# Graph-network kernel on one core: the maxima loop of VectorE turned by one scan, and ScalarE emptying the gather ring eight turns ahead

## The chip, the cores and the metric

One core of one Trainium2 chip runs the whole program in one launch. The metric is the device time of that launch in microseconds (us); lower is better. The kernel before takes 5715.32 us (median of 3 runs, 5713.85 to 5719.56).

## The reference, cut to what matters

Four graph layers run on 3125 nodes with 16 features and 103125 edges, which come sorted by their target node `dst`. Each layer's result is added to the nodes and normalised. The change lies in the first half of the fourth layer, the maximum over the edges of a node:

```python
def _L3_gnn_ref(feat, efeat, W_msg, b_msg, W_attn, b_attn, src, dst):
    ...
    w_m = (efeat @ W_msg + b_msg).reshape(E, in_f, -1)
    w_a = (efeat @ W_attn + b_attn).reshape(E, in_f, -1)
    h_src = feat[src][:, :, None]
    e1 = w_m * h_src
    e2 = w_a * h_src
    seg_max = jax.ops.segment_max(e2, dst, num_segments=N)
    ex = jnp.exp(e2 - seg_max[dst])
    denom = jax.ops.segment_sum(ex, dst, num_segments=N)
    attn = ex / denom[dst]
    ft = jax.ops.segment_sum(e1 * attn, dst, num_segments=N)
    return ft.sum(axis=1)
```

For each edge, 16 x 16 products `e2` are formed; `seg_max` is their maximum over all edges of one target node.

## The kernel before, in words

**Tiles.** 125 edges make a column, three columns a group, 275 groups hold all edges. A turn is 15 columns (5 groups), and there are 55 turns. Since an end of a node tile can fall inside a group, a schedule in SBUF (`sched`) lists 300 steps, and each step names a group and a tile of 125 nodes. An engine reads those numbers into registers by a register load (`groups_of`, `tiles_of`, both through line 384).

**Rows of the source nodes.** Layer four needs `feat[src]` for every edge, as rows in `rows_of`. In each turn the last group's rows come from a one-hot matmul, all of them in a pass of their own ahead of the maxima (the M pass, from 3150 to 3281 us: TensorE line 1754, VectorE lines 1394 to 1412). The other four groups come by gathers: GpSimd issues three indirect DMAs per group (line 629, 125 rows each) into a ring that holds one turn. ScalarE empties a part of the ring as it lands (`empty_part`: copy the three columns to `rows_of`, then copy the next turn's indices to `stage`, which lets GpSimd gather that part for the next turn). The copies are recorded on line 690. The copy to `rows_of` raises the semaphore `l3_rows`, on which the products of VectorE wait.

**The maxima pass** (pass A, from 3294 to 4412 us), for each step `s`:

- TensorE: transposes of the products of step s+1 (line 1783), transposes back of the maxima of step s (line 1792), the weights of step s+3 (line 1775), and `a_sum` of step s-1 (line 1800), which picks each node's last edge.
- VectorE: `a_scan`, two running maxima along the edges of the step (line 1457); `a_product` of step s+2 (lines 1448, 1449); `a_add` of step s-2 into the node table (line 1463).
- ScalarE: `maxima(s)`: distances (line 870) and their one-hots (line 874), then the carry, the last column of the scan that the next group starts from, and the copy of the transposed maxima out of PSUM (both line 690).
- SyncE loads the penalties and features of a step.

Scan s+1 waits for the transposes of step s+1 and for the carry of scan s. The transposes of step s+1 wait for scan s, because their bank is single.

**What orders the work.** Each engine runs its own instructions in the order of its code; semaphores tie them together. VectorE's loop (line 1478) has two steps per trip. What stands between the last vector instruction of a trip and the first of the next is called the joint here: the loop's count and branch and two register loads, of four group numbers and of two tile numbers. ScalarE's loop (line 885) has two turns per trip, ten steps; before each of the first four steps of a turn it empties one part of the ring, for the turn that follows the one in work. Only turn 0 is emptied ahead of the loop. The last 30 steps have nothing to empty.

Of the kernel before, what the change touches and what calls it, by code (L numbers as in the profile page):

```python
# [12 lines left out]
DVE, PE, ACTE, SP = mybir.EngineType.DVE, mybir.EngineType.PE, mybir.EngineType.Activation, mybir.EngineType.SP  # L13
# [10 lines left out]
PARTS = 5  # L24
SLOTS = PARTS * G
TURNS = C // SLOTS
# [7 lines left out]
STEPS = GROUPS + T  # L34
# [16 lines left out]
TBW = TB * P  # L51
NB = T // TB
EXTRA = STEPS - GROUPS
ATT_PIECES = 25
PIECE = C * F // TURNS
KW = 6 * F + 3
# [96 lines left out]
def build(nc, x, src_pc, dst_pc, dst_next_pc, src_flat, dst_flat, dst_prev_flat, group_ends, ef_pc, efT, type_pc,  # L153
          weight_pc, W1, b1, W2, b2, Ws, WaT, VT, wcompT, l2w, slw, Wmsg, bmsg, Wattn, battn, out):
    ctx = ExitStack()
    with ctx:
        def sb(name, shape, dt=FP32):
            return ctx.enter_context(nc.sbuf_tensor(name, shape, dt))
# [26 lines left out]
        src_i = sb("src_i", [P, C + SLOTS], I32)  # L185
# [140 lines left out]
        def ev(name):  # L326
            if name not in names:
                names[name] = sem(name)
            return names[name]
# [52 lines left out]
        def scheduled(engine, first, n, greatest, schedule=sched):  # L382

            return nc.values_load_multi_w_load_instructions(
                schedule[0:1, ds(first, n)], engines=(engine,), min_val=0, max_val=greatest,
                skip_runtime_bounds_check_because="the schedule is clamped when it is computed")[1]

        def groups_of(engine, step, n):
            return scheduled(engine, step, n, GROUPS - 1)

        def tiles_of(engine, step, n):
            return scheduled(engine, step + STEPS, n, T)
# [209 lines left out]
        def _(pool):  # L602
# [12 lines left out]
            pool.wait_ge(ev("relf_ready"), 1)  # L615
            with pool.Fori(0, ATT_PIECES) as it:
                pool.wait_ge(c_made, it * 2 + 2)
                some = ef_sb[:, ds(it * (C // ATT_PIECES), C // ATT_PIECES), :]
                nc.gpsimd.tensor_tensor(some, some, a_rows[:, 1:2, :].to_broadcast([P, C // ATT_PIECES, F]), ALU.mult).then_inc(ev("att_product"), 1)

# [68 lines left out]
        def _(act):  # L689
# [12 lines left out]
            def empty_part(it, part, idx):  # L702

                act.wait_ge(s_gathered[part], it * (16 * G) + 16 * G)
                c, col = part * G, it * SLOTS + part * G
                copy(rows_of[:, ds(col, G), :], ring[:, c:c + G, 0:F]).then_inc(l3_rows, 1 + (part == PARTS - 2))
                copy(stage[:, c:c + G], idx[:, ds(col + SLOTS, G)]).then_inc(s_part[part], 1)
# [127 lines left out]
            with act.Fori(0, BLOCKS // 4) as it:  # L835
                for u in range(4):
                    for j, g in enumerate(groups_of(ACTE, it * (4 * PARTS) + u * PARTS, PARTS)):
                        s = it * (4 * PARTS) + (u * PARTS + j)
# [25 lines left out]
            def maxima(s, par):  # L864

                g = groups_of(ACTE, s, 1)[0]
                A_se.wait(act, s)
                for k in range(G):
                    one = ds(s * G + k, 1)
                    ins = nc.scalar.activation(distance_a[:, k, :], iota[0:P, 0:P], ACT.Abs, scale=-1.0, bias=step_dst[:, one, 1:2].rearrange("p a b -> p (a b)"))  # L870
                ins.then_inc(ev("A_dist"), 1)
                act.wait_ge(ev("A_dist"), s + 1)
                A_sc.wait(act, s - 1)
                A_se.on(nc.scalar.activation(SE[par], distance_a, ACT.Relu, scale=-1.0, bias=one_col[:]))
                A_scan.wait(act, s + 1)
                copy(carry[:, :, ds(g + 1, 1)], run_max[par][:, :, GE - 1:GE]).then_inc(ev("A_carry"), 1)
                act.wait_ge(ev("A_trb"), s + 1)
                copy(run_maxT[par][:, 0:2, :], bank[0:P, 4, :].rearrange("p (g w) -> p g w", g=2))
                A_copy.on(copy(run_maxT[par][:, 2, :], bank[0:P, 5, 0:FF]))
# [2 lines left out]
            stage_first(src_i)  # L882
            for part in range(PARTS - 1):
                empty_part(0, part, src_i)
            with act.Fori(0, (TURNS - 1) // 2) as it:
                for half in range(2):
                    for part in range(PARTS):
                        step = half * PARTS + part
                        if part < PARTS - 1:
                            empty_part(it * 2 + (half + 1), part, src_i)  # L890
                        maxima(it * (2 * PARTS) + step, step % 2)
            act.sem_inc(l3_rows, EXTRA)
            with act.Fori((TURNS - 1) * PARTS // 2, STEPS // 2) as it:
                for par in range(2):
                    maxima(it * 2 + par, par)

            nc.scalar.activation(warm[:], pcol[0:P, :], ACT.Exp, scale=0.0)
            with act.Fori(0, STEPS // B_SLOTS) as it:
                for sl in range(B_SLOTS):
                    s = it * B_SLOTS + sl  # L900
# [13 lines left out]
        def _(dve):  # L914
# [344 lines left out]
            def next_onehots(it):  # L1259
                for slot in range(2):  # L1260
                    dve.wait_ge(c_out[slot], it * 16 + 16)
                    dst_onehots(it * 2 + (slot + 2), slot)

            with dve.Fori(0, BLOCKS // 2 - 1 - ATT_PIECES) as it:
                next_onehots(it)
            with dve.Fori(0, ATT_PIECES) as it:
                next_onehots(it + (BLOCKS // 2 - 1 - ATT_PIECES))
                dve.wait_ge(ev("att_product"), it + 1)
# [175 lines left out]
            def a_product(s, sl, g):  # L1444
                dve.wait_ge(l3_rows, s + 1)
                A_w.wait(dve, s + 1)
                xs = rows_of[:, ds(g * G, G), :].unsqueeze(3)
                v.tensor_tensor(e2[sl][:, 0:2, :].rearrange("p g (i o) -> p g i o", i=F), bank[0:P, 0, :].rearrange("p (g i o) -> p g i o", g=2, i=F), xs[:, 0:2].to_broadcast([P, 2, F, F]), ALU.mult)
                A_e2.on(v.tensor_tensor(e2[sl][:, 2, :].rearrange("p (i o) -> p i o", i=F), bank[0:P, 1, 0:FF].rearrange("p (i o) -> p i o", i=F), xs[:, 2].to_broadcast([P, F, F]), ALU.mult))

            def a_scan(s, sl, row_count, g):
                if not (isinstance(s, int) and s == 0):
                    dve.wait_ge(ev("A_carry"), s)
                dve.wait_ge(ev(f"A_pen{sl}"), row_count)
                dve.wait_ge(ev("A_tr"), s + 1)
                for half in range(2):
                    ins = v.tensor_tensor_scan(run_max[sl][:, half, :], rows[sl], bank[:, 2 + half, 0:GE], carry[:, half, ds(g, 1)], ALU.add, ALU.max)  # L1457
                A_scan.on(ins)

            def a_add(s, sl, t):  # L1460
                A_add.wait(dve, s)
                A_sc.wait(dve, s + 1)
                A_add.on(v.tensor_tensor(Macc[:, ds(t, 1), :], bank[0:P, 6 + sl, 0:FF].unsqueeze(1), Macc[:, ds(t, 1), :], ALU.add))

            def a_step(s, sl, row_count, g, g_ahead=None, t_behind=None):

                a_scan(s, sl, row_count, g)
                if g_ahead is not None:
                    a_product(s + 2, sl, g_ahead)
                if t_behind is not None:  # L1470
                    a_add(s - 2, sl, t_behind)

            groups = groups_of(DVE, 0, 4)
            for s in range(2):
                a_product(s, s, groups[s])
            for s in range(2):
                a_step(s, s, 16, groups[s], groups[s + 2])
            with dve.Fori(0, STEPS // 2 - 2) as it:
                groups, tiles = groups_of(DVE, it * 2 + 2, 4), tiles_of(DVE, it * 2, 2)
                for sl in range(2):  # L1480
                    a_step(it * 2 + (sl + 2), sl, it * 16 + 32, groups[sl], groups[sl + 2], tiles[sl])
            groups, tiles = groups_of(DVE, STEPS - 2, 2), tiles_of(DVE, STEPS - 4, 4)
            for sl in range(2):
                a_step(STEPS - 2 + sl, sl, 16 * (STEPS // 2), groups[sl], None, tiles[sl])
            for sl in range(2):
                a_add(STEPS - 2 + sl, sl, tiles[sl + 2])
            A_add.wait(dve, STEPS)

            do(v.tensor_copy(M16[0], Macc))
# [34 lines left out]
            groups, n = groups_of(DVE, 0, B_SLOTS), B_SLOTS  # L1524
# [5 lines left out]
            with dve.Fori(0, STEPS // n - 2) as it:  # L1530
                groups, tiles = groups_of(DVE, it * n + n, n), tiles_of(DVE, it * n, n)
                for j in range(n):
                    s = it * n + (j + n)
# [4 lines left out]
            groups, tiles = groups_of(DVE, STEPS - n, n), tiles_of(DVE, STEPS - 2 * n, 2 * n)  # L1538
            for j in range(n):
                s = STEPS - n + j  # L1540
# [363 lines left out]
```

## Time and profile before

| | us |
|---|---|
| median of 3 runs | 5715.32 |
| the profiled execution, its time | 5724.02 |
| the profiled execution, its span | 5721.9 |
| TensorE busy in the span | 4415.7 (77%) |
| VectorE busy | 4318.5 (75%) |
| ScalarE busy | 2936.8 (51%) |
| GpSimd busy | 3207.5 (56%) |
| M pass | 3150 to 3281 |
| pass A, first scan to last scan | 3293.83 to 4412.5 |
| second pass of the layer (pass B) | 4435 to 5640 |

The shares of the whole span mix five passes with different limits. What this change is worth is read from pass A alone: its timeline on VectorE, the rows of its register loads, and the rows of the gathers. The chain of waits that the page follows back from the end reaches only to 4434.60 us, the start of pass B, and says nothing of pass A.

### The profile page before, as it was taken

To read this page: it belongs to the slowest core of one execution; us is meant where nothing else is said; L and a number is where in the kernel's file an instruction comes from. 1 tells how busy PE (TensorE), PEld (TensorE's weight loads), DVE (VectorE), ACT (ScalarE), POOL (GpSimd) and SP (SyncE) were. 2 spreads that over 40 slices of the span, in tenths; PEclk is the share of its full clock that TensorE was granted. 3 is DMA by queue.
4 is the path that set the end of the run, shared out by engine and by line. 5 is a ranking of instruction groups with operands and counts; after the bars stand their busy time and mean duration, and the time that the engine had idled before them with its cause. 6 is when DMAs were issued, how large, how long until landed. Compare 5 with 4: busy or idle time off the path is not lost. (4 is left out here: it accounts for less than half of the span.)

```text
span 5721.9 us, 126440 instructions
## 1 busy us (share of the span) xinstructions
PE 4415.7 (77%) x29811; PEld 3179.5 (56%) x29812; DVE 4318.5 (75%) x7320; ACT 2936.8 (51%) x6356; POOL 3207.5 (56%) x2486
## 2 busy tenths in 40 slices
PE   1258876777658888857886688888887999999994
PEld 0246654565536666636664666777666455555552
DVE  4856653555469999966664788888888899999998
ACT  1446643566423333316663067777776555555552
POOL 0157763666557776727774277777770444444442
PEclk8589996888769888869997899999999999999997
DMA  3433332444423333323342133443442222222220
GB/s 115 165 73 88 93 88 58 116 115 117 115 61 79 79 79 80 82 59 78 89 93 73 42 77 77 77 77 78 77 76 59 67 66 65 66 66 66 65 65 25
DMA packets 386172, 455.76 MB, mean 80 GB/s; under 512 B 150616, under 2 KB 318314, under 8 KB 386001
## 3 DMA queue, kind: packets, MB, share of 16 engines
q1 hardware_dynamic: 315926, 435.08, 27.2%
q0 software_dynamic: 68640, 19.90, 5.2%
q8 instruction: 25, 0.41, 0.0%
q10 hardware_dynamic: 1560, 0.18, 0.0%
q14 instruction: 21, 0.17, 0.0%
HBM read 400.43 MB, written 52.05 MB: 79 GB/s over the span
## 5 line engine op out<-in xcount | busy, mean ns | idle before, releaser
L644 POOL DMA_INDIRECT work<-table,work x990 | 1210.3, 1223 | 686.0 <-issue 370.3
L1681 PE MATMUL bank<-msplit,work 125*128 125x208 bf16 x8910 | 1029.1, 270 | 104.6 <-DVE wide L1016 39.8
L629 POOL DMA_INDIRECT ring<-table,stage x660 | 798.1, 1209 | 407.7 <-issue 267.8
L1681 PEld LDWEIGHTS bank<-msplit,work 125*128 125x128 bf16 x8910 | 814.9, 104 | 158.8 <-ACT work L725 40.3
L666 POOL DMA_INDIRECT wide<-x_table,wide x495 | 611.4, 1235 | 321.1 <-issue 136.4
L690 ACT ACTIVATE wide<-wide 125x240 f32 (+2 forms) x715 | 313.1, 447 | 814.3 <-DVE wide L1039 371.6
L1457 DVE TENSOR_TENSOR_SCAN work<-work,carry,bank 128x375 f32<-128x375 f32 x600 | 563.0, 981 | 197.4 <-issue 141.5
L686 POOL TENSOR_TENSOR work<-work 125x768 f32<-125x768 f32 x200 | 364.4, 1822 | 595.6 <-ACT work L902 595.6
L1691 PE MATMUL bank<-wide 125*128 x2700 | 409.2, 199 | 345.0 <-issue 253.4
L1016 DVE TENSOR_TENSOR wide<-bank,work 125x416 f32<-125x416 f32 (+1 forms) x825 | 444.5, 543 | 276.5 <-PE bank L1681 270.0
L1691 PEld LDWEIGHTS bank<-wide 125*128 125x128 bf16 x2700 | 261.5, 99 | 589.7 <-issue 522.0
L1851 PE MATMUL bank<-work 125*125 125x512 f32 x1200 | 549.4, 594 | 0.0
L721 ACT ACTIVATE work<-work,lows 125x1125 bf16<-125x1125 bf16 x330 | 388.3, 1225 | 135.8 <-DMA work<-key_dram 126.2
L1800 PE MATMUL bank<-work 125*125 125x256 f32 x1800 | 439.0, 378 | 0.0
L1021 DVE TENSOR_REDUCE work<-wide 125x32 f32<-125x416 f32 (+1 forms) x825 | 425.5, 532 | 0.0
L1623 PE MATMUL bank<-work,wide 90*128 90x256 bf16 x2475 | 380.3, 299 | 33.6 <-DVE wide L1123 32.4
L1783 PE MATMUL bank<-ident,work 125*128 125x125 f32 x1800 | 251.5, 276 | 198.5 <-DVE work L1457 197.2
L690 ACT ACTIVATE work<-bank 125x512 f32<-125x512 f32 x600 | 261.9, 489 | 258.4 <-PE bank L1792 258.4
L1510 DVE TENSOR_TENSOR work<-bank,wide 125x1536 f32<-125x1536 f32 x200 | 350.6, 1753 | 55.9 <-issue 51.7
L725 ACT ACTIVATE work<-work,one_col 125x1125 bf16<-125x1125 bf16 x330 | 388.7, 1226 | 5.4
L1783 PEld LDWEIGHTS bank<-ident,work 125*128 125x128 f32 x1800 | 190.4, 143 | 298.4 <-issue 296.7
L902 ACT ACTIVATE work<-work 125x768 f32<-125x768 f32 x200 | 168.8, 844 | 364.7 <-DVE work L1517 364.7
(259 smaller groups left out, 8544.9 us busy)
## 6 DMA issues: line engine op xcount, KB each, us to landing
wide<-S_dram SPq DMA_DIRECT2D x240, 480.0 KB, 3.5
work<-pen_dram SPq DMA_DIRECT2D x300, 187.5 KB
work<-key_dram SPq DMA_DIRECT2D x165, 281.2 KB, 3.9
work<-in_dst_flat SPq DMA_DIRECT2D x200, 183.1 KB
work<-ef_parts SPq DMA_DIRECT2D x500, 72.5 KB
S_dram<-work SPq DMA_DIRECT2D x60, 480.0 KB, 2.5
wide<-rel_dram SPq DMA_DIRECT2D x55, 468.8 KB
ef_parts<-wide SPq DMA_DIRECT2D x330, 58.6 KB
```

The costliest lines, as they stand in the source:

```text
L629: pool.indirect_dma_start(out=ring[:, k, 0:width], out_offset=None, in_=source, in_offset=bass.IndirectOffsetOnAxis(ap=stage[:, k:k + 1].b ...
L644: pool.indirect_dma_start(out=tring[par][:, NT + k, :], out_offset=None, in_=source, in_offset=bass.IndirectOffsetOnAxis(ap=tstage[par][:, ...
L666: pool.indirect_dma_start(out=tring1[par][:, NT1 + k, :], out_offset=None, in_=x_table, in_offset=bass.IndirectOffsetOnAxis(ap=tstage1[par ...
L690: copy = lambda o, i: nc.scalar.activation(o, i, ACT.Copy)
L1016: v.tensor_tensor(picked[j][:, 0:n_of], source, mask[par][:, 2 * j:2 * j + n_of, :].unsqueeze(2).to_broadcast([P, n_of, F, TH]), ALU.mult) ...
L1021: ins = v.tensor_reduce(tring[par][:, 2 * j:2 * j + n_of, :], picked[j][:, 0:n_of], X, ALU.add)
L1457: ins = v.tensor_tensor_scan(run_max[sl][:, half, :], rows[sl], bank[:, 2 + half, 0:GE], carry[:, half, ds(g, 1)], ALU.add, ALU.max)
L1681: ins = mm(bank[:, j % 4, c * 256:c * 256 + UW], oh[par][:, m, (2 * j + c) * P:(2 * j + c) * P + 128], parts[:, q, m, :, :].rearrange("p f ...
L1691: ins = mm(acc[:, ds(tile * AW, 3 * F)], Sb[slot][0:P, j * G + k, :], V[:, ds(group * G + k, 1), :, :].rearrange("p c q f -> p (c q f)"), ...
L1783: ins = nc.tensor.transpose(bank[:, 2 + half, k * P:(k + 1) * P], e2[sl][:, k, half * 128:(half + 1) * 128], idn)
L1800: ins = mm(bank[0:P, 6 + sl, 0:FF], SE[sl][:, k, :], run_maxT[sl][:, k, :], start=(k == 0), stop=(k == G - 1))
L1851: ins = mm(bank[0:P, 5 + sl, :], SB[sl][:, k, :], EP[sl][:, k, :, :].rearrange("p i w -> p (i w)"), start=(k == 0), stop=(k == G - 1))
```

## The change

Two edits, both in pass A. VectorE's loop is turned: the scan of step 2 moves ahead of the loop, and a trip now is product, add, scan, product, add, scan, so the joint follows a scan and precedes a product. The order of the vector instructions themselves stays as it was. The first register load of a trip now brings three group numbers instead of four; the second still brings two tile numbers. ScalarE now empties turns 1 to 8 ahead of its maxima, in a loop of its own, and then stays nine turns ahead of the turn in work, where it was one ahead; its last loop, with nothing to empty, has 70 steps instead of 30.

```diff
+AHEAD = 8
...
             for part in range(PARTS - 1):
                 empty_part(0, part, src_i)
-            with act.Fori(0, (TURNS - 1) // 2) as it:
+            with act.Fori(0, AHEAD) as it:
+                for part in range(PARTS - 1):
+                    empty_part(it + 1, part, src_i)
+            with act.Fori(0, (TURNS - 1 - AHEAD) // 2) as it:
                 for half in range(2):
                     for part in range(PARTS):
                         step = half * PARTS + part
                         if part < PARTS - 1:
-                            empty_part(it * 2 + (half + 1), part, src_i)
+                            empty_part(it * 2 + (half + 1 + AHEAD), part, src_i)
                         maxima(it * (2 * PARTS) + step, step % 2)
             act.sem_inc(l3_rows, EXTRA)
-            with act.Fori((TURNS - 1) * PARTS // 2, STEPS // 2) as it:
+            with act.Fori((TURNS - 1 - AHEAD) * PARTS // 2, STEPS // 2) as it:
...
             for s in range(2):
-                a_step(s, s, 16, groups[s], groups[s + 2])
+                a_scan(s, s, 16, groups[s])
+                a_product(s + 2, s, groups[s + 2])
+            a_scan(2, 0, 32, groups[2])
             with dve.Fori(0, STEPS // 2 - 2) as it:
-                groups, tiles = groups_of(DVE, it * 2 + 2, 4), tiles_of(DVE, it * 2, 2)
-                for sl in range(2):
-                    a_step(it * 2 + (sl + 2), sl, it * 16 + 32, groups[sl], groups[sl + 2], tiles[sl])
+                groups, tiles = groups_of(DVE, it * 2 + 3, 3), tiles_of(DVE, it * 2, 2)
+                for j in range(2):
+                    a_product(it * 2 + (j + 4), j, groups[j + 1])
+                    a_add(it * 2 + j, j, tiles[j])
+                    a_scan(it * 2 + (j + 3), 1 - j, it * 16 + 16 * (j + 2), groups[j])
...
```

**VectorE, the joint of its maxima loop.** Before, the loop starts with its two register loads and then goes straight to the scan (printed here as SCALAR_TENSOR_TENSOR; L1457 is the scan):

```order
L1478 UNCONDITIONAL_BRANCH
L1478 ISA
L384 TENSOR_LOAD sched
L384 ISA
L384 TENSOR_LOAD sched
L1454 ISA [waits A_carry]
L1455 REGISTER_ALU [waits A_pen0]
L1457 ISA [waits A_tr]
L1457 SCALAR_TENSOR_TENSOR work<-work,carry,bank 128x375
```

The scan is the first vector instruction behind the loads.

Before, a trip ends with the add, the shortest instruction of the three kinds, and the count and the branch:

```order
L1449 TENSOR_TENSOR work<-bank,wide 125x256
L1463 ISA [waits A_sc,A_add]
L1463 TENSOR_TENSOR wide<-bank,wide 125x256
L1478 REGISTER_ALU
L1478 COMPARE_AND_BRANCH
```

The add is the last vector instruction ahead of the loads.

Now the loop starts with the loads and goes to the product (L1452 and L1453 are the lines 1448 and 1449 of before, L385 is 384, L1476 is 1478):

```order
L1476 UNCONDITIONAL_BRANCH
L1476 ISA
L385 TENSOR_LOAD sched
L385 ISA
L385 TENSOR_LOAD sched
L1449 REGISTER_ALU
L104 REGISTER_ALU [waits l3_rows]
L1452 ISA [waits A_w]
L1452 TENSOR_TENSOR work<-bank,wide 125x512
```

The product has taken the scan's place behind the loads.

And a trip ends with the two halves of a scan (L1461 is 1457 of before):

```order
L1461 ISA [waits A_tr,A_pen0]
L1461 SCALAR_TENSOR_TENSOR work<-work,carry,bank 128x375
L1461 ISA
L1461 SCALAR_TENSOR_TENSOR work<-work,carry,bank 128x375
L1476 REGISTER_ALU
L1476 COMPARE_AND_BRANCH
```

The loads have moved from between an add and a scan to between a scan and a product; no vector instruction has changed its place among the others.

**ScalarE, the start of the pass.** Before, after turn 0 is emptied, the loop empties one part of turn 1 and goes on to the distances of step 0 (L870):

```order
L885 UNCONDITIONAL_BRANCH
L885 ISA
L690 ISA [waits gathered0]
L690 ACTIVATE wide<-ring 125x48
L690 ISA
L690 ACTIVATE stage<-src_i 125x3
L384 ISA
L384 TENSOR_LOAD sched
L103 REGISTER_ALU
L870 ISA [waits A_se]
```

One part of one turn stood between turn 0 and step 0.

Now a loop (L886) of eight trips stands ahead; of a trip's four parts the last is shown, and behind it the start of the main loop (L889; L691 is 690 of before):

```order
L691 ISA [waits gathered3]
L691 ACTIVATE wide<-ring 125x48
L691 ISA
L691 ACTIVATE stage<-src_i 125x3
L886 REGISTER_ALU
L886 COMPARE_AND_BRANCH
L889 UNCONDITIONAL_BRANCH
L889 ISA
L691 ISA [waits gathered0]
L691 ACTIVATE wide<-ring 125x48
```

The waits for the gathers of turns 1 to 8, and of the first part of turn 9, now stand ahead of everything that ScalarE does in pass A.

## Rows read from the trace of the kernel before

**Rows 1.** Busy time by stretch (us from the span's start); PEclk is TensorE's granted clock.

```profile
core 0: us, PE busy (x) PEld busy (x) DVE busy (x) ACT busy (x) POOL busy (x), PEclk, DMA share, GB/s
3150.00:3281.00 131.00, 94.63 (x990) 90.80 (x990) 103.55 (x148) 2.67 (x13) 32.78 (x27) 0.92 0.20 43
3281.00:3294.00 13.00, 3.03 (x12) 2.25 (x12) 7.74 (x6) 0.61 (x1) 0.00 (x0) 0.60 0.20 52
...
3600.00:4284.00 684.00, 561.55 (x3831) 478.53 (x3830) 562.81 (x913) 488.81 (x1573) 530.89 (x440) 1.00 0.40 77
```

**Rows 2.** Timeline of VectorE in pass A: start, us, engine, line, instruction [idle before].

```profile
3603.99 1.87 DVE L1457 TENSOR_TENSOR_SCAN work<-work,carry,bank 128x375 f32<-128x375 f32 x2
3605.78 0.67 DVE L1448 TENSOR_TENSOR work<-bank,wide 125x512 f32<-125x512 f32 x1
...
3606.70 0.42 DVE L1463 TENSOR_TENSOR wide<-bank,wide 125x256 f32 x1
3608.09 1.88 DVE L1457 TENSOR_TENSOR_SCAN work<-work,carry,bank 128x375 f32<-128x375 f32 x2 [0.98 <-ACT carry L690]
...
3611.14 1.87 DVE L1457 TENSOR_TENSOR_SCAN work<-work,carry,bank 128x375 f32<-128x375 f32 x2
...
3615.86 1.88 DVE L1457 TENSOR_TENSOR_SCAN work<-work,carry,bank 128x375 f32<-128x375 f32 x2 [1.61 <-issue]
```

**Rows 3.** Line 1457, the scans: VectorE's idle time before them, by releaser, and times.

```profile
  issue: 141.5, 94
  ACT carry L690: 54.0, 55
```

**Rows 4.** Register loads of VectorE, min/median/max ns: two joints of pass A, pass B.

```profile
L384 DVEq TENSOR_LOAD <-sched x2: 359/444/528, 3606.7 to 3607.2; - x2
...
L384 DVEq TENSOR_LOAD <-sched x2: 547/760/972, 3613.9 to 3615.0; - x2
...
L384 DVEq TENSOR_LOAD <-sched x196: 737/745/762, 4451.1 to 5616.5; - x196
```

**Rows 5.** Timeline of TensorE in pass A: `a_sum` ahead of a short and a long joint.

```profile
3604.64 1.46 PE L1800 MATMUL bank<-work 125*125 125x256 f32 x6
...
3611.78 1.46 PE L1800 MATMUL bank<-work 125*125 125x256 f32 x6
```

**Rows 6.** Timeline of GpSimd: gathers in the M pass, and the first in pass A.

```profile
3153.76 1.21 POOL L629 DMA_INDIRECT ring<-table,stage  x1 [73.52 <-issue]
...
3175.09 1.21 POOL L629 DMA_INDIRECT ring<-table,stage  x1 [0.30 <-issue]
...
3193.25 1.21 POOL L629 DMA_INDIRECT ring<-table,stage  x1 [0.30 <-issue]
3300.65 1.21 POOL L629 DMA_INDIRECT ring<-table,stage  x1 [106.18 <-ACT stage L690]
```

**Rows 7.** Line 629, 633 gathers, 3290 to 4290 us: GpSimd's idle time by releaser.

```profile
  issue: 187.0, 601
  ACT stage L690: 139.3, 32
```

**Rows 8.** Timeline of ScalarE: emptying a part, the first carry, one step.

```profile
3177.94 0.24 ACT L690 ACTIVATE wide<-ring 125x48 f32 x1 [4.50 <-DMA ring<-table,stage]
...
3295.84 0.21 ACT L690 ACTIVATE carry<-work 128x2 f32 x1 [14.19 <-DVE work L1457]
...
3605.27 0.24 ACT L690 ACTIVATE wide<-ring 125x48 f32 x1
...
3607.01 0.19 ACT L690 ACTIVATE carry<-work 128x2 f32 x1
```

**Rows 9.** Timeline of VectorE: the scan of step 229 and that of step 299.

```profile
4149.74 1.87 DVE L1457 TENSOR_TENSOR_SCAN work<-work,carry,bank 128x375 f32<-128x375 f32 x2
...
4410.64 1.88 DVE L1457 TENSOR_TENSOR_SCAN work<-work,carry,bank 128x375 f32<-128x375 f32 x2 [0.90 <-PE bank L1783]
```

**Rows 10.** Line 1398, VectorE's one-hots in the M pass, min/median/max ns.

```profile
L1398 DVE TENSOR_SCALAR wide<-wide,lows x22: 692/705/967, 3160.7 to 3267.3; 125x1875 bf16<-125x1875 bf16 x22
```

More of the change, by code:

```diff
@@ L1463, in a_add @@
                 A_add.on(v.tensor_tensor(Macc[:, ds(t, 1), :], bank[0:P, 6 + sl, 0:FF].unsqueeze(1), Macc[:, ds(t, 1), :], ALU.add))
[L1465 to L1471, printed above, removed]
             groups = groups_of(DVE, 0, 4)
@@ L1476, in _ @@
             for s in range(2):
-                a_step(s, s, 16, groups[s], groups[s + 2])
+                a_scan(s, s, 16, groups[s])
+                a_product(s + 2, s, groups[s + 2])
+            a_scan(2, 0, 32, groups[2])
             with dve.Fori(0, STEPS // 2 - 2) as it:
-                groups, tiles = groups_of(DVE, it * 2 + 2, 4), tiles_of(DVE, it * 2, 2)
-                for sl in range(2):
-                    a_step(it * 2 + (sl + 2), sl, it * 16 + 32, groups[sl], groups[sl + 2], tiles[sl])
[L1482 to L1486, printed above, removed]
+                groups, tiles = groups_of(DVE, it * 2 + 3, 3), tiles_of(DVE, it * 2, 2)
[3 more added lines that the diff above has]
+                    a_scan(it * 2 + (j + 3), 1 - j, it * 16 + 16 * (j + 2), groups[j])
+            group, tiles = groups_of(DVE, STEPS - 1, 1)[0], tiles_of(DVE, STEPS - 4, 4)
+            a_add(STEPS - 4, 0, tiles[0])
+            a_scan(STEPS - 1, 1, 16 * (STEPS // 2), group)
+            for s in range(1, 4):
+                a_add(STEPS - 4 + s, s % 2, tiles[s])
             A_add.wait(dve, STEPS)
```

## The prediction

> **What bounds the kernel now.** The edit touches pass A alone, so I read that pass, not the shares of the whole span. First the stretches: from 3600 to 4284 us VectorE and TensorE are both busy 82% (562.81 and 561.55 of 684 us), GpSimd 78%, ScalarE 71% [rows 1]. No engine is full, so something between them costs time. The timeline of VectorE shows what. A scan starts at 3603.99, the next at 3608.09, then 3611.14 and 3615.86 [rows 2]: inside a trip of two steps a step takes 3.04 us (3608.09 to 3611.14) with no gap, and ahead of every second scan VectorE is idle, 0.98 and 1.61 us. Over the pass that is 141.5 + 54.0 us before 149 scans, 1.31 us each [rows 3]. The releasers named there ("issue", the carry) are not to be believed: the carry ended at 3607.01 + 0.19 = 3607.20 [rows 8], 0.89 us before the scan that it is said to have released.
>
> What ends the gap is the joint's register loads. The short joint's two loads take 0.359 + 0.528 = 0.887 us, the long one's 0.972 + 0.547 = 1.519 us [rows 4]; the gaps are 0.98 and 1.61, both 0.09 us longer. The long one is four numbers too, every other trip. So four numbers cost 0.36 or 0.97 in turn, two cost 0.53, and three, in pass B, 0.745 every time (737 to 762 ns). A pair of steps therefore takes 2 x 3.04 = 6.08 us plus a mean joint: from scan 229 to scan 299, 4149.74 to 4410.64 [rows 9], 260.9 us for 70 steps, 3.727 a step, 7.45 a pair.
>
> Then the gathers. One turn is 12 gathers, and undisturbed they take 3193.25 - 3175.09 = 18.16 us [rows 6]. Pass A takes 5 x 3.727 = 18.63 us a turn. GpSimd is thus 97% as slow as the pass: it waits for ScalarE 139.3 us [rows 7], of which 106.18 is the one wait for pass A to begin [rows 6], leaving 33 us. A faster pass A will run into the gathers at once.
>
> **The joint, turned.** No vector instruction is added or removed; each of 148 trips loads three numbers for four. The loads are 0.745 + 0.53 = 1.275 us now, against a mean of 1.20 before, so they get 0.07 us dearer; what counts is what lies beside them. VectorE's queue works ahead: at 3606.7 the first load starts while the add still runs (3606.70 + 0.42) [rows 2, 4]. The queue's whole time in a joint: the matmuls of `a_sum`, which the add waits for, end at 3604.64 + 1.46 = 3606.10, and the scan starts at 3608.09, 1.99 us later; in the long joint 3611.78 + 1.46 = 3613.24 to 3615.86, 2.62 us [rows 2, 5]. Less the loads, 1.10 us both times for the add's release, the branch and the scan's own waits. Behind a scan there is no add to release, so I take 1.0 (an estimate). The joint then needs 1.0 + 1.275 = 2.27 us from the scan's start, and the scan covers 3605.78 - 3603.99 = 1.79. **0.48 us stays open per pair.** Bounds: nothing (a queue that starts earlier), 2.27 (one that waits for the scan's end, against which the load beside the add speaks). I take 0.48 since it is worked out from two joints that agree. A pair is then 6.56 us, a step 3.28. The next limit is close below: without a gap the scan would have started at 3606.70 + 0.33 = 3607.03, before the carry's end at 3607.20, so ScalarE would hold a pair at some 6.3 us; without emptying (0.22 us) at 6.1.
>
> The Trainium skill (DMA: Bandwidth & Descriptors, "Latency and other measured facts") gives a register load a floor of about 600 ns. By it two loads are an estimated 1.2 us, 0.40 stays open, and the result is 2.6 us lower; the trace has 0.359 and 0.745, so I keep the rows.
>
> **ScalarE's eight turns.** Added ahead of step 0: the waits for gathers 13 to 108 (turns 1 to 8), and before step 0's own work the first part of turn 9, gather 111. Queued behind them on ScalarE are the distances and the carry of step 0, and behind that carry stands scan 1, and with it every engine. Gather 15 starts at 3175.09, so gather 111 starts at 3175.09 + 8 x 18.16 = 3320.4, ends 1.21 later, and has landed 3177.94 - 3176.30 = 1.64 after that, as gather 15 did [rows 6, 8]. From emptying to carry is 3607.01 - 3605.27 = 1.74: the first carry comes at 3325.0, against 3295.84 now [rows 8]. **The pass starts 29 us later.** The copies themselves (0.24 us and an index copy per part) lie in that wait and cost nothing. GpSimd's 106 us wait and its 33 us of small ones go.
>
> From there to turn 54, ScalarE stands before each part until it is gathered: four of five steps wait for a gather nine turns ahead of their own. At 3.28 us a step the pass would need 16.4 us a turn, so it is held to GpSimd's 18.16. This ends with gather 660, the last part, in step 228. Gather 660 starts 645/12 turns behind gather 15, at 3175.09 + 53.75 x 18.16 = 4151.2; plus 1.21, 1.64 and 1.93 (emptying to the carry's end) it is 4156.0. Only then can scan 229 start, where it starts at 4149.74 today [rows 9]: late 29 at the start, still late 6 here.
>
> Then 70 steps without gathers: 35 pairs x 6.56 = 229.6 us, against 260.9. SyncE's penalty loads, TensorE's order and pass B are as before.
>
> **The sum.** 4156.0 + 229.6 = 4385.6 for the start of scan 299, against 4410.64: **25.0 us less.** That is made against the profiled execution (5724.02 us, span 5721.9; it would be 5699.0). That execution lies 8.7 us over the median of the three runs, 5715.32, from which I take the same 25.0: **5690.3 us.**
>
> **Rivals.**
> 1. *The joint is as open as before* (slower). If the loads show behind the scan as they do behind the add, 1.275 + 0.09 us, a pair is 7.45, a turn 18.6, the gathers hold nothing, and the late start stays: +29, 5744 us. For it: every gap in the trace equals the loads, whatever ran ahead. Against it: the 1.1 us of release, branch and waits is hidden behind product and add already, and the scan is 1.8 us long. It decides from an open joint of 0.48 + 25.0/35 = 1.19 us on. Chance 0.11.
> 2. *The joint is hidden fully.* 35 x 6.08 = 212.8: 41.8 less, 5673.5. ScalarE's chain speaks against most of it. Chance 0.07.
> 3. *The gathers run late or the joint is half open*, the gain is 5 us or so, 5710: a part emptied more than 13.6 us late (nine gathers of the other parts) stops GpSimd, and each us is lost at the end. TensorE could cause it: it has no work from the first transposes to the first carry, its clock was at 0.60 around 3281 to 3294 [rows 1], and at 1.2 GHz a step of some 3.06 us busy (561.55 / 183.5 steps) takes 6.1, more than the gathers' 3.63. A few such steps fit into the 13.6 us. Chance 0.10.
> 4. *VectorE's M pass holds the gathers up.* Its 22 one-hots run 0.705 us each [rows 10]; if no gather could be issued beside them, 15.5 us would be lost: 5706. Gathers 15 to 27 stood beside such instructions at full pace [rows 6]. Chance 0.03. The Trainium skill (SBUF — State Buffer, "SBUF: two separate sides") says that descriptors of GpSimd's DMAs can't be written while VectorE holds the port pair that both share; gathers at 1.51 us in both passes show no such loss here.
> 5. *TensorE stays at 1.2 GHz in the gaps of the gather-bound stretch.* 228 steps at 6.1 instead of 3.73: some 540 us more. It idles 18% there now at a clock of 1.00 [rows 1], and 17% then. Chance 0.01.
> That ScalarE's lead does nothing by itself is no rival but part of the forecast: it moves 108 gathers under the M pass and pays for it with the start.
>
> **How the numbers follow.** The forecast, 5680 to 5702, has 0.68. A measurement of this kernel tells some 0.2%, 11.4 us, from no change, so "faster" ends at 5703.9. Faster: 0.68 + 0.07 + 0.01 of case 4 = 0.76. Slower: case 1 and 5, 0.12. Same: case 3 and the rest of 4, 0.12. The range leaves out the slower cases and most of case 2: 5675 to 5713, holding 0.68 + 0.10 + 0.03 of the cases fully.
>
> **What would show it.** In the changed profile: gathers 18.16 us a turn without a wait from 3154 to 4152 and none over 1 us for ScalarE; first carry near 3325; scan 229 near 4156; then pairs of 6.56 us, with some 0.5 us of idle time before the product (not the scan) of every second step; loads of 0.745 and 0.53 us in every trip. I am wrong if the gap before that product is over 1.19 us, if gaps stay before scans in the last 70 steps, or if ScalarE isn't held by gathers between steps 0 and 228.

## The result and the profile after

The changed kernel takes **5708.93 us** (median of 20 runs, 5701.11 to 5717.83); the kernel before, run beside it, 5720.02 us (20 runs, 5713.85 to 5730.34). The ratio is 0.9981, 95% interval 0.9974 to 0.9987: 11.1 us faster, where 25.0 were forecast. The profiled execution took 5709.57 us, its span is 5707.7, so 14.2 us less than the span of before. Lines moved: 1461, 1452, 1467, 630, 691 and 385 are 1457, 1448, 1463, 629, 690 and 384 of before; pass B's lines kept their numbers.

Pass A first, the pass that the change edits. The scans of steps 0, 1, 229 and 299, in VectorE's timeline of the changed kernel:

```profile
3295.91 1.87 DVE L1461 TENSOR_TENSOR_SCAN work<-work,carry,bank 128x375 f32<-128x375 f32 x2
...
3324.68 1.88 DVE L1461 TENSOR_TENSOR_SCAN work<-work,carry,bank 128x375 f32<-128x375 f32 x2 [25.97 <-ACT carry L691]
...
4155.75 1.87 DVE L1461 TENSOR_TENSOR_SCAN work<-work,carry,bank 128x375 f32<-128x375 f32 x2
...
4385.86 1.88 DVE L1461 TENSOR_TENSOR_SCAN work<-work,carry,bank 128x375 f32<-128x375 f32 x2 [0.76 <-ACT carry L691]
```

Step 0 starts 2.1 us later than before, step 1 waits 25.97 us for the first carry, step 229 comes at 4155.75 and step 299 at 4385.86, where it stood at 4410.64 [rows 9]: 24.8 us earlier. Two trips of the loop in the last 70 steps, same view:

```profile
4270.77 1.88 DVE L1461 TENSOR_TENSOR_SCAN work<-work,carry,bank 128x375 f32<-128x375 f32 x2
4273.02 0.69 DVE L1452 TENSOR_TENSOR work<-bank,wide 125x512 f32<-125x512 f32 x1 [0.37 <-issue]
...
4274.29 1.87 DVE L1461 TENSOR_TENSOR_SCAN work<-work,carry,bank 128x375 f32<-128x375 f32 x2
4276.08 0.67 DVE L1452 TENSOR_TENSOR work<-bank,wide 125x512 f32<-125x512 f32 x1
...
4277.35 1.88 DVE L1461 TENSOR_TENSOR_SCAN work<-work,carry,bank 128x375 f32<-128x375 f32 x2
4279.62 0.69 DVE L1452 TENSOR_TENSOR work<-bank,wide 125x512 f32<-125x512 f32 x1 [0.38 <-issue]
```

A pair takes 6.58 us (4270.77 to 4277.35). The gap has moved from the scan of every second step [rows 2] to the product, 0.37 us where it was 0.98 or 1.61. By the two lines, VectorE's idle time from 3290 to 4388 us, first ahead of the scans (line 1461), then ahead of the products (line 1452):

```profile
  ACT carry L691: 89.4, 50
  issue: 2.1, 13
  PE bank L1783: 0.9, 2
```

```profile
  issue: 56.6, 141
```

The 141.5 us of "issue" before the scans [rows 3] are 2.1. Of the 89.4 us that now wait for the carry, 25.97 are the start and 0.8 stand behind 4152 us; the others lie in the steps that the gathers hold. The gathers, GpSimd's line 630, what it waited for and who waited for it:

```profile
L630 POOL DMA_INDIRECT ring<-table,stage x660: 1205/1209/1372, 3152.6 to 4150.1; - x165
...
  issue: 258.8, 614
  ACT stage L691: 14.0, 46
...
  ACT wide L691: 212.8, 77
```

The last gather starts at 4150.10, there is no long wait for ScalarE (14.0 us in 46), and ScalarE waits 212.8 us for what is gathered. The stretches of the pass, busy time of each engine, then the clock:

```profile
core 0: us, PE busy (x) PEld busy (x) DVE busy (x) ACT busy (x) POOL busy (x), PEclk, DMA share, GB/s
3150.00:3281.00 131.00, 96.00 (x990) 91.73 (x990) 102.30 (x145) 9.13 (x54) 102.83 (x85) 0.91 0.25 47
3281.00:3327.00 46.00, 7.59 (x32) 6.11 (x33) 14.47 (x15) 6.15 (x29) 36.55 (x32) 0.55 0.18 27
3327.00:4152.00 825.00, 721.18 (x4754) 609.18 (x4753) 708.12 (x1132) 604.10 (x1949) 659.17 (x546) 0.98 0.40 79
4152.00:4388.00 236.00, 222.59 (x1502) 188.43 (x1501) 222.02 (x357) 177.55 (x504) 4.98 (x1) 1.00 0.36 80
```

In the last stretch, free of gathers, TensorE and VectorE are busy 94% of the time (222.59 and 222.02 of 236 us), where the kernel before had 82% from 3600 to 4284 us [rows 1].

**Where the rest went.** The span is cut at the first and the last scan of pass A. Before: first scan 3293.83, from there to scan 299 1116.81, behind it 5721.9 - 4410.64 = 1311.26. After: 3295.91, 1089.95, and 5707.7 - 4385.86 = 1321.84. Pass A's own length fell by 26.9 us, and **what stands behind it, which no edit touched, grew by 10.6.** It is pass B. Busy time from 4500 to 5400 us, before:

```profile
4500.00:5400.00 900.00, 899.81 (x3382) 467.09 (x3381) 860.12 (x1128) 523.50 (x1129) 411.81 (x226) 1.00 0.21 66
```

and after:

```profile
4500.00:5400.00 900.00, 891.62 (x3350) 462.87 (x3349) 851.34 (x1118) 518.09 (x1117) 407.69 (x224) 1.00 0.21 65
```

TensorE was busy 899.81 of 900 us there; now 891.62, with 0.9% idle. The joint of VectorE's loop in pass B shows as the idle time ahead of the product (line 1510) that heads a trip. Two such products of the kernel before, three trips apart:

```profile
4803.40 1.76 DVE L1510 TENSOR_TENSOR work<-bank,wide 125x1536 f32<-125x1536 f32 x1 [0.52 <-issue]
...
4839.32 1.76 DVE L1510 TENSOR_TENSOR work<-bank,wide 125x1536 f32<-125x1536 f32 x1 [0.54 <-issue]
```

and two of the changed kernel, three trips apart:

```profile
4805.64 1.76 DVE L1510 TENSOR_TENSOR work<-bank,wide 125x1536 f32<-125x1536 f32 x1 [0.66 <-issue]
...
4841.88 1.76 DVE L1510 TENSOR_TENSOR work<-bank,wide 125x1536 f32<-125x1536 f32 x1 [0.64 <-issue]
```

The idle time before that product is 0.52 to 0.54 us before and 0.64 to 0.66 after; a trip of three steps takes 35.92/3 = 11.97 us before and 36.24/3 = 12.08 after. The loop has 98 trips: 98 x 0.11 = 10.8 us, which is the growth. It is not the register loads: they take 744 ns in the median, as before [rows 4].

```profile
L385 DVEq TENSOR_LOAD <-sched x150: 737/744/762, 4501.4 to 5396.7; - x150
```

It is where VectorE's instruction stream stalls. Line 1510 again, one trip, with the register instruction ahead of the product (DVEq, VectorE's sequencer), before:

```profile
L1510 DVEq FUSED_REGOPS  x1: 69/69/69, 4803.3 to 4803.3; - x1
L1510 DVE TENSOR_TENSOR work<-bank,wide x1: 1759/1759/1759, 4803.4 to 4803.4; 125x1536 f32<-125x1536 f32 x1
```

and after:

```profile
L1510 DVEq FUSED_REGOPS  x1: 69/69/69, 4805.4 to 4805.4; - x1
L1510 DVE TENSOR_TENSOR work<-bank,wide x1: 1757/1757/1757, 4805.6 to 4805.6; 125x1536 f32<-125x1536 f32 x1
```

Register instruction and product start 0.1 us apart before, 0.2 after. The instruction records of this loop, taken over some 70 trips from 4550 to 5400 us, give it in ns, as medians counted from the start of the first half of a trip's last subtraction (line 1516); in the program the loop's branch and the two loads of the joint come behind it, then the register instructions of two waits and of the product, the product itself, and a register instruction (line 1502) for the wait behind it:

| ns | second load | 1st wait | 2nd wait | the product's register instruction | product | line 1502 | trip |
|---|---|---|---|---|---|---|---|
| before | 1064 | 1846 | 1932 | 2020 | 2136 | **2276** | 11973 |
| after | 1064 | 1847 | 1935 | 2022 | **2254** | 2274 | 12088 |

Everything is the same to 3 ns but one stall of 117 ns. Before, it stands behind the product, where the product covers it; after, ahead of it. By the edit in pass A VectorE's program, as the kernel builds it, has 1218 instructions ahead of pass B's loop instead of 1217, and that alone could have moved it. The experiments test this.

### The profile page after: what moved, and what is told of

Read it like the earlier page. It is cut to its first block and busy times, and to the rows that moved or that the text cites. A ratio compares the mean times of both kernels' runs of the same rounds, so it can differ in the third digit from the quotient of the medians.

```text
span 5707.7 us, 126669 instructions
## 1 busy us (share of the span) xinstructions
PE 4451.9 (78%) x29811; PEld 3212.5 (56%) x29812; DVE 4335.2 (76%) x7320; ACT 2935.8 (51%) x6356; POOL 3208.5 (56%) x2486
## 5 line engine op out<-in xcount | busy, mean ns | idle before, releaser
L1681 PE MATMUL bank<-msplit,work 125*128 125x208 bf16 x8910 | 1052.9, 274 | 106.5 <-DVE wide L1020 45.1
L1681 PEld LDWEIGHTS bank<-msplit,work 125*128 125x128 bf16 x8910 | 831.9, 106 | 166.3 <-DVE wide L1020 43.2
L691 ACT ACTIVATE wide<-wide 125x240 f32 (+2 forms) x715 | 313.1, 447 | 819.9 <-DVE wide L1043 378.2
L1461 DVE TENSOR_TENSOR_SCAN work<-work,carry,bank 128x375 f32<-128x375 f32 x600 | 563.2, 980 | 93.2 <-ACT carry L691 89.4
L691 ACT ACTIVATE work<-bank 125x512 f32<-125x512 f32 x600 | 261.0, 487 | 201.7 <-PE bank L1792 200.1
L1800 PEld LDWEIGHTS bank<-work 125*125 125x125 f32 x1800 | 318.4, 190 | 37.5
```

The lines of the kernel that those rows point to most:

```text
L691: copy = lambda o, i: nc.scalar.activation(o, i, ACT.Copy)
L1681: ins = mm(bank[:, j % 4, c * 256:c * 256 + UW], oh[par][:, m, (2 * j + c) * P:(2 * j + c) * P + 128], parts[:, q, m, :, :].rearrange("p f ...
L1800: ins = mm(bank[0:P, 6 + sl, 0:FF], SE[sl][:, k, :], run_maxT[sl][:, k, :], start=(k == 0), stop=(k == G - 1))
```

## The experiments

Each job ran the kernel before beside its own kernels; its medians there were 5714.31 us (21 runs, the first four experiments) and 5714.41 us (15 runs, the others). "Trip" is pass B's trip, from the same medians as above; "pass A" is first to last scan; "behind" is from scan 299 to the end of the span; both come from one profiled execution of each kernel. The changed kernel and 1, 2 and 5 have the same pass A, and theirs are 1089.95 to 1093.84 us, so rows that differ by 4 us there are not told apart.

| kernel | median us, runs | ratio to before, 95% | pass A us | behind us | stall in pass B's joint | trip ns |
|---|---|---|---|---|---|---|
| before | 5720.02, 20 | 1 | 1116.81 | 1311.26 | behind the product | 11973 |
| after | 5708.93, 20 | 0.9981, 0.9974 to 0.9987 | 1089.95 | 1321.84 | ahead of the product | 12088 |
| 1, after + 1 idle instruction | 5704.50, 11 | 0.9983, 0.9974 to 0.9992 | 1093.84 | 1321.15 | two instructions earlier | 12092 |
| 2, after + 2 | 5704.51, 11 | 0.9983, 0.9974 to 0.9992 | 1090.21 | 1321.78 | one earlier still | 12087 |
| 3, the turn only | 5677.70, 5 | 0.9935, 0.9922 to 0.9949 | 1067.49 | 1321.01 | as after | 12092 |
| 4, the turn, four turns ahead | 5675.26, 5 | 0.9929, 0.9916 to 0.9943 | 1061.77 | 1321.78 | as after | 12088 |
| 5, after less 1 instruction | 5694.07, 5 | 0.9961, 0.9948 to 0.9975 | 1090.04 | 1310.81 | behind the product | 11974 |
| 6, before + 1 idle instruction | 5725.33, 11 | 1.0016, 1.0007 to 1.0026 | 1116.91 | 1321.16 | two instructions earlier than before | 12090 |
| 7, eight turns ahead only | 5742.30, 5 | 1.0053, 1.0039 to 1.0066 | 1142.66 | 1309.41 | behind the product | 11971 |
| 8, four turns, less 1 instruction | 5659.34, 4 | 0.9897, 0.9882 to 0.9912 | 1063.14 | 1309.46 | behind the product | 11972 |

**1 and 2: idle instructions ahead of pass B.** Added to the changed kernel behind line 1491, once (1) and twice (2):

```diff
             v.memset(Macc, 0.0).then_inc(ev("M_ready"), 1)
+            for _ in range(1):
+                do(v.memset(nt[2][:], 0.0))
```

> The changed kernel with one idle memset of VectorE (125x25 of scratch) ahead of pass B; nothing else differs. Theory 1 (place of the code): in pass B of the changed kernel the product at the head of each trip starts 231 ns after its register instruction, against 116 ns before the change, because the turned loop made VectorE's program longer ahead of it; one more instruction shifts it again. Then the trip may go from 12.09 us back to 11.97, 98 trips, some 11 us: about 5698 us. Theory 2 (rhythm: the engines entered pass B in another relation): the shift changes nothing, the trip stays at 12.09 and the time at about 5709 us.

> The changed kernel with two idle memsets ahead of pass B. Theory 1 (place of the code): the 231 ns ahead of the first product can differ from the run with one memset; if it is 116 in one of the two and 231 in the other, the place of the code decides it, 5698 against 5709 us. Theory 2 (rhythm): both runs alike, trip 12.09 us, about 5709 us.

The ratio stays at 0.9983 in both, and the trip at 12.09 us. That the next shift might give 11.97 back did not come true. But the stall did move. With one idle instruction (and the wait behind it) the product's register instruction and the product are 115 ns apart again (2140 and 2255), and the stall stands between the register instructions of the two waits (1847 and 2052, where it was 1847 and 1935). With two, of which the second adds one instruction more, it stands ahead of the first of them (1963, where it was 1847). So a theory of a fixed rhythm that the engines fell into, which predicts the same stall at the same instruction, is wrong as well, though its number was met. All three places are in the chain that leads to the product, so the cost is the same: the added instructions shift the stall the wrong way.

**3: the turn of VectorE's loop alone.** ScalarE as before, one turn ahead:

```diff
-            with act.Fori(0, AHEAD) as it:
-                for part in range(PARTS - 1):
-                    empty_part(it + 1, part, src_i)
-            with act.Fori(0, (TURNS - 1 - AHEAD) // 2) as it:
+            with act.Fori(0, (TURNS - 1) // 2) as it:
...
-                            empty_part(it * 2 + (half + 1 + AHEAD), part, src_i)
+                            empty_part(it * 2 + (half + 1), part, src_i)
```

> VectorE's loop turned, ScalarE as before (one turn ahead). Theory 1: the turn carries the gain and the eight turns ahead cost 29 us at the start of pass A; alone, the pass starts at 3294 again, GpSimd's gathers run from 3300 at 18.16 us a turn to about 4260, and 30 steps at 3.3 us end the pass: scan 299 starts near 4358, against 4386 in the changed kernel and 4411 before; with pass B as in the changed kernel about 5682 us. Rival: the gathers need the lead, the ring of one turn makes ScalarE wait at each part, and scan 299 comes at 4386 or later, 5709 us or more.

**4: the turn, and four turns ahead.**

```diff
-AHEAD = 8
+AHEAD = 4
```

> The changed kernel with four turns ahead for eight. Theory 1: turns 0 to 4 are gathered by 3246, before pass A can start (3281), so the start costs nothing and 4 turns more than without a lead lie under the M pass; scan 299 near 4350, about 5674 us with pass B as in the changed kernel. Rival: the last 50 steps, in which nothing is gathered, weigh as they did with eight; scan 299 between 4370 and 4386, 5694 to 5709 us.

Both are faster than the changed kernel, by 0.46% and 0.52% of the time before. Their medians are 37 and 39 us under the kernel before of their job; the expected 5682 and 5674 would be 38 and 46 under 5720.02. The times do not tell the two apart, as the intervals of their ratios overlap. Scan 299 came 7 us behind the expected 4358 with the turn alone, 3.4 of them since the first scan came later, and at the expected 4350 with four turns, by luck: its first scan came 4.8 us earlier than in the kernel before, and its pass A of 1061.77 us is some 6 longer than the 1056 from 3294 to 4350. Why both are faster than eight turns ahead, GpSimd's gathers (line 630) tell. With the turn alone:

```profile
L630 POOL DMA_INDIRECT ring<-table,stage x660: 1205/1209/1522, 3157.0 to 4260.8; - x165
...
  ACT stage L691: 122.3, 54
```

and with four turns ahead:

```profile
L630 POOL DMA_INDIRECT ring<-table,stage x660: 1205/1209/1667, 3146.9 to 4180.0; - x165
...
  ACT stage L691: 52.5, 59
```

The last gather starts at 4260.8, 4180.0 and, with eight turns, 4150.1, but behind its part stand 30, 50 and 70 steps without gathers. At 3.28 us a step these are 98, 164 and 230 us, so the scan of step 299 should be near 4359, 4344 and 4380, and some us later for the way from a gather to its scan. It is, with the turn alone, with four turns, and with eight at 4385.86:

```profile
4364.89 1.88 DVE L1458 TENSOR_TENSOR_SCAN work<-work,carry,bank 128x375 f32<-128x375 f32 x2 [0.76 <-ACT carry L691]
```

```profile
4350.82 1.88 DVE L1461 TENSOR_TENSOR_SCAN work<-work,carry,bank 128x375 f32<-128x375 f32 x2 [0.76 <-ACT carry L691]
```

Counted from each kernel's own first scan (3297.40, 3289.05, 3295.91), the last gather starts at 963.4, 891.0 and 854.2 us. The first four turns thus win 72.4 us for the gathers and put 20 more steps behind them, 65.6 us: 6.8 won, and pass A is 5.7 shorter, little more than the 3.9 us by which equal passes differ; that four turns are better than none is worked out from the gathers and not shown by the times. The next four win only 36.8 for the same 65.6: 28.8 lost, and pass A is 28.2 longer, which is clear of that spread. The start makes the difference. Four turns fit under the M pass: the first carry comes 2 us behind the first scan, and it is ScalarE that waits there, 14.15 us, for the scan:

```profile
3291.06 0.21 ACT L691 ACTIVATE carry<-work 128x2 f32 x1 [14.15 <-DVE work L1461]
```

With eight the carry comes 28 us behind the first scan:

```profile
3324.35 0.19 ACT L691 ACTIVATE carry<-work 128x2 f32 x1
```

**5: one instruction of VectorE fewer ahead of pass B.** The opening credit of `B_add` is given by ScalarE, in the changed kernel:

```diff
             nc.scalar.activation(warm[:], pcol[0:P, :], ACT.Exp, scale=0.0)
+            B_add.give(act)
...
-            for sg in (B_em, B_d, B_add):
+            for sg in (B_em, B_d):
                 sg.give(dve)
```

> The changed kernel with one instruction of VectorE fewer ahead of pass B (the opening credit of B_add is given by ScalarE). Theory 1 (the 0.117 us stall in VectorE's instructions sits at a place of the code, and the change pushed it from behind pass B's product to ahead of it): one instruction fewer puts it behind the product again, pass B's trip goes back from 12.09 to 11.97 us, and with 98 trips the time falls by 11 to 12 us against the changed kernel, to about 21 to 23 us under the kernel before (ratio near 0.996); scan 299 stays near 4386. Theory 2 (the new trip of pass B is a rhythm set by where pass A leaves the engines, not by the code's place): the trip stays at 12.09 us and the ratio near 0.998.

**6: the kernel before with one idle instruction**, the edit of experiment 1 in the kernel before.

> The kernel before with one idle VectorE instruction (a memset that nobody reads, and its wait) ahead of pass B, nothing else. Theory 1 (place of the code): the stall moves from behind the product to ahead of it as in the changed kernel, the trip of pass B goes from 11.97 to 12.09 us, and the time is 11 to 12 us over the kernel before (ratio near 1.002), with pass A as it was (scan 299 near 4410). Theory 2 (what pass A leaves): pass B's trip stays at 11.97 us and the time is the kernel before's.

These two decide. With one instruction fewer TensorE is full again in pass B (busy from 4500 to 5400 us):

```profile
4500.00:5400.00 900.00, 899.82 (x3381) 467.12 (x3381) 860.10 (x1128) 523.37 (x1129) 411.69 (x226) 1.00 0.21 66
```

and the product at the head of VectorE's trip comes after 0.53 us, two trips in 23.93 us:

```profile
4807.16 1.76 DVE L1511 TENSOR_TENSOR work<-bank,wide 125x1536 f32<-125x1536 f32 x1 [0.54 <-issue]
...
4831.09 1.76 DVE L1511 TENSOR_TENSOR work<-bank,wide 125x1536 f32<-125x1536 f32 x1 [0.53 <-issue]
```

The kernel before, with its idle instruction, has the pass B of the changed kernel:

```profile
4500.00:5400.00 900.00, 891.56 (x3356) 463.13 (x3355) 851.47 (x1117) 518.58 (x1118) 406.73 (x224) 1.00 0.21 65
```

```profile
4807.76 1.76 DVE L1512 TENSOR_TENSOR work<-bank,wide 125x1536 f32<-125x1536 f32 x1 [0.64 <-issue]
...
4831.96 1.76 DVE L1512 TENSOR_TENSOR work<-bank,wide 125x1536 f32<-125x1536 f32 x1 [0.66 <-issue]
```

with 0.64 and 0.66 us of idle time and two trips in 24.20 us. Its pass A is 1116.91 us, as before. The stall stands ahead of the product's register instruction (1933 and 2138 ns, where it was 1932 and 2020), two instructions earlier than in the kernel before, as far as the same edit moved it in experiment 1. The times follow: 5694.07 us, 20.3 under the kernel before of its job (21 to 23 were expected), and 5725.33, 10.9 above. What stands behind pass A takes 1310.81 and 1321.16 us, as in the kernel before and in the changed one. So 9 to 11 of the 13.9 us that the gain fell short by (25.0 - 11.1) go and come with an instruction in VectorE's program: 9.2 by the medians (20.3 - 11.1), 11.0 by what stands behind pass A, and 10.9 when the kernel before is slowed.

**7: ScalarE's eight turns alone**, VectorE's loop as before.

> The kernel before with ScalarE's eight turns ahead alone; VectorE's loop of the maxima is as before. Theory (the turns ahead move pass A's start 29 us later and buy nothing unless the joint is closed): first scan near 3296, steps of 3.73 us from there to the end, scan 299 at 4432 to 4440, so 22 to 29 us over the kernel before (ratio 1.004 to 1.005), pass B's trip at 11.97 us since VectorE's code is the one of before. Rival (the ring's gathers also held the steps of before): the steps fall under 3.73 us and the time is within 10 us of the kernel before or under it.

First and last scan of pass A:

```profile
3287.03 1.87 DVE L1461 TENSOR_TENSOR_SCAN work<-work,carry,bank 128x375 f32<-128x375 f32 x2
...
4429.69 1.88 DVE L1461 TENSOR_TENSOR_SCAN work<-work,carry,bank 128x375 f32<-128x375 f32 x2 [0.90 <-PE bank L1787]
```

1142.66 us against 1116.81: 25.8 lost, the late start of the first carry (3315.27, 28 us behind the scan) at the old pace. The scan of step 299 is at 4429.69, a little ahead of the expected 4432, since this execution came to pass A 6.8 us earlier. Pass B's trip is 11.97 us, as VectorE's program is the one of before. The ratio is 1.0053: the eight turns alone make the kernel slower.

**8: four turns ahead and one instruction fewer.** Experiments 4 and 5 together.

> VectorE's loop turned, ScalarE four turns ahead instead of eight, and one instruction of VectorE fewer ahead of pass B. If the two findings add up: scan 299 near 4351 as with four turns alone, pass B's trip 11.97 instead of 12.09 us, so 11 to 12 us under the run with four turns alone, about 50 us under the kernel before (ratio near 0.991). If the place of the code is not what slows pass B: ratio near 0.993, as with four turns alone.

5659.34 us, 0.9897 of before (0.9882 to 0.9912), 55 us less and the best of all. Pass A and what is behind it, by its scans and by pass B's busy time:

```profile
3286.60 1.87 DVE L1462 TENSOR_TENSOR_SCAN work<-work,carry,bank 128x375 f32<-128x375 f32 x2
...
4349.74 1.88 DVE L1462 TENSOR_TENSOR_SCAN work<-work,carry,bank 128x375 f32<-128x375 f32 x2 [0.76 <-ACT carry L691]
```

```profile
4500.00:5400.00 900.00, 899.82 (x3387) 467.53 (x3386) 859.60 (x1128) 523.93 (x1130) 410.96 (x226) 1.00 0.21 66
```

Both findings add up in the span: 1063.14 us for pass A (1061.77 in experiment 4) and 1309.46 behind it (1310.81 in experiment 5). By the medians it is 15.9 us under experiment 4 where 11 to 12 were expected, with four and five runs; behind pass A it is 12.3.

## Why the prediction was wrong

**What held.** Inside pass A the sum came out. The joint behind a scan was estimated at 0.48 us open. The product comes 0.37 us after the scan, where in the other step it starts 0.08 before the scan's end (4274.29 + 1.87 and 4276.08), so 0.45 are open; the step with the joint takes 3.52 us (4270.77 to 4274.29), the other 3.06, a pair 6.58 against 6.56. The gathers: no long wait, the last at 4150.1 (4151.2 forecast). The first carry at 3324.35 (3325.0), scan 229 at 4155.75 (4156.0), scan 299 at 4385.86 (4385.6). The gain of 25.0 us up to scan 299 is 24.8 in the trace. That it fits to 0.3 us is luck in part: the gathers started 1.2 us earlier than in the execution it was worked out from, and the way from the last of them to scan 229 took 5.65 us where 4.78 were added. The estimate of 1.0 us for the joint's other instructions carried the sum and was good.

**What failed.** "SyncE's penalty loads, TensorE's order and pass B are as before." This step of the forecast put pass B's share at nothing, without a row for it. No instruction of pass B was changed, and yet it costs 10.6 us more. Its loads did stay (737/745/762 ns [rows 4], now 737/744/762), but the place of the stall didn't. Before, pass B had no slack: TensorE was busy 899.81 of 900 us, and VectorE's chain was just as long, 860.12 us busy and 39.9 idle ahead of the 75 products that head a trip. So 117 ns more in the joint are 115 ns more per trip. I had read pass B for the price of a load and not for its slack; the row of its busy time would have told that anything longer in VectorE's joint there is paid in full. Which way a shift of the code would push the stall, no row of before told.

**The account.** The time forecast, 5690.3 us, is 18.6 below the median. 4.7 of these are the base: the kernel before has a median of 5720.02 over 20 runs, and 5715.32 over the three shown. 10.6 are pass B. The other 3.3 are not explained by a step: the profiled executions lie 14.45 us apart (5724.02 and 5709.57), the medians 11.1, with runs of one kernel up to 16 us apart. The range, 5675 to 5713, holds the result only because it reached out to rival 3, which is not what happened.

**The rivals.** Rival 1 (the joint as open as before) fell with the 0.37 us gaps. In experiment 7, its late start without a closed joint, the mechanism shows as worked out: 25.8 us in pass A for the 29 of the forecast. Rival 2 (joint hidden fully, 6.08 us a pair) fell too. Rival 3 gave nearly the measured time for a wrong reason: no part was late, the pairs of 6.58 us are as forecast. Rival 4 (one-hots holding the gathers) fell: the gathers run from 3152.6 under the M pass, and the last one starts 997.5 us later, 659 steps of 1.514 us. Rival 5 (TensorE at 1.2 GHz between steps) was seen in small pieces, told below, and none of its 540 us shows. The loads of a joint of pass A, one trip:

```profile
L385 DVEq TENSOR_LOAD <-sched x2: 519/632/746, 4271.3 to 4272.2; - x2
```

three numbers take 0.746 us and two 0.519. For the floor of about 600 ns that the Trainium skill gives a register load (DMA: Bandwidth & Descriptors, "Latency and other measured facts"), the rows decide: one is below it and one above; before, both loads of the short joint were below it, 0.359 and 0.528 us [rows 4].

**What the forecast did not ask.** The change has two parts, and the sum was made for both together. In pass A's own length, which the stall doesn't touch, the turn alone wins 49.3 us (1116.81 to 1067.49), with four turns ahead 55.0, with eight 26.9. So the eight turns take back 22.5 of what the turn of the loop gives. The late start and the 70 steps behind the last gather were in the working, right to a us, but never set against the turn by itself.

## What to carry to other kernels

Before calling a stage untouched, read its slack: where one engine is full to 0.1% and the chain of another is just as long, a tenth of a us in an instruction stream is paid in every trip, and an edit elsewhere in the same engine's program can move one. When a change has two parts, work out each alone; here a lead of four turns fits under the work ahead and eight turns delay the start by more than they win. If a result is off by a constant per trip in a loop nobody touched, add or drop one instruction ahead of that loop, and compare the loop's trip and the place of the stall in it: in experiments 1 and 2 only the place moved.

## What the runs showed of the hardware

The stall of about 117 ns in VectorE's stream stands at a place of the program, not at an instruction: one instruction fewer ahead of the loop moves it one instruction later, an idle instruction with its wait two earlier. It was in pass B's joint, or just behind the product that ends it, in all ten kernels profiled. Counted in VectorE's program as each kernel builds it, the place is the same in all: 1217 instructions stand ahead of pass B's loop in the kernel before and in 5, 7 and 8, 1218 in the changed kernel and in 3 and 4, 1219 in 6, 1220 in 1 and 1221 in 2, and the stall stands ahead of the loop's ninth, eighth, seventh, sixth and fifth instruction, which is always number 1226. More idle instructions, which by this count would bring it to the loads of the joint, were not tried. What it is was only argued: the place suggests the fetching of instructions, but no packet of an instruction queue ran from 4500 to 5400 us in either kernel's trace, so it isn't a transfer from memory that the profile shows. How large the pieces are whose border it would be was not tried.

TensorE's granted clock fell to its lower level in the changed pass A, where the kernel before shows 1.00 from 3600 to 4284 us [rows 1]. In windows of the changed kernel:

```profile
3485.00:3486.00 1.00, 0.00 (x0) 0.00 (x0) 1.00 (x2) 0.97 (x4) 0.70 (x2) 1.00 0.00 0
3487.00:3488.00 1.00, 1.00 (x6) 1.00 (x6) 1.00 (x4) 0.00 (x0) 0.71 (x1) 0.50 0.24 78
3491.00:3492.00 1.00, 1.00 (x11) 1.00 (x10) 0.42 (x1) 0.70 (x2) 0.70 (x2) 1.00 0.41 129
```

behind a wait of TensorE (no matmul ran from 3485 to 3486) the clock is 0.50, so 1.2 GHz of 2.4, from 3487 to 3488, and back at 1.00 by 3491. The mean over 3327 to 4152 us is 0.98. It cost nothing to be seen: scan 229 comes as forecast from the gathers alone.
